# Moving the W_proj ternarization ahead of the attention rows, and a finer wait between transposes

**Profile.** How to read it: one execution, slowest core, us unless ns; L and a number is a source line. 1 busy time by engine, 2 the same in 40 slices (tenths; PEclk the granted TensorE clock), 3 DMA queues, 4 the chain that set the end, 5 groups by cost and what they waited for, 6 DMA issues and landing times.

```text
span 4158.5 us, 67468 instructions; the slowest of 8 cores (4149.8 to 4158.5 us)
## 1 busy us (share of the span) xinstructions
PE 2981.6 (72%) x22164; PEld 1986.6 (48%) x22164; DVE 2375.1 (57%) x5973; ACT 868.2 (21%) x2127; POOL 93.8 (2%) x180
## 2 busy tenths in 40 slices
PE   0002104198989898989898989898989898989897
PEld 0002004065656565656565656565656565656564
DVE  4558284256565656565656565555555565656544
ACT  1110042022222222222222222222222222222211
POOL 0000210200000000000000000000000000000000
PEclk9999999999999999999999989999999898989898
DMA  3335363000000000000000000000000000000000
GB/s 122 106 117 183 56 199 121 6 6 21 1 21 1 21 1 21 1 21 1 21 1 21 1 21 1 21 1 21 1 21 1 21 1 21 1 21 1 11 1 11
DMA packets 38408, 130.28 MB, mean 31 GB/s; under 512 B 7216, under 2 KB 7344, under 8 KB 38064
## 3 DMA queue, kind: packets, MB, share of 16 engines
q1 hardware_dynamic: 18864, 67.22, 5.1%
q0 software_dynamic: 14592, 41.98, 3.4%
q10 hardware_dynamic: 4608, 16.78, 1.2%
HBM read 109.15 MB, written 16.78 MB: 30 GB/s over the span
## 4 chain that ended last, share of the span: by engine, by line
PE 64%; DVE 12%; DMA 8%; issue 5%; ACT 5%; ACTq 2%; DVEq 2%; POOL 1%; SPq 0%; POOLq 0%
PE fc_ps L619 31%; PE proj_ps L223 29%; DMA x1s<-wpT 5%; DVE cols L51 3%; PE trp_ps L605 3%; ACT l2t_t L51 3%; ACTq L50 2%; DVEq L50 2%; DVE bnp L51 2%; DMA l2t_t<-svb 1%; DMA l2t_t<-vb 1%; DVE rrq L51 1%; DVE gps_t L51 1%; DVE l2t_t L51 1%; DVE x1s L51 1%
## 5 line engine op out<-in xcount | busy, mean ns | idle before, releaser
L619 PE MATMUL fc_ps<-l2t_t,qf_t 128*128 128x256 bf16 x12288 | 1460.6, 277 | 14.1 <-ACT l2t_t L51 14.1
L223 PE MATMUL proj_ps<-qp_t,gps_t 128*128 128x512 bf16 x6144 | 1409.4, 379 | 64.3 <-DVE gps_t L51 64.1
L619 PEld LDWEIGHTS fc_ps<-l2t_t,qf_t 128*128 128x128 bf16 x12288 | 1219.1, 99 | 278.1 <-issue 16.7
L223 PEld LDWEIGHTS proj_ps<-qp_t,gps_t 128*128 128x128 bf16 x6144 | 596.7, 98 | 697.5 <-issue 82.9
L51 ACT ACTIVATE g<-fc_ps 128x256 f32<-128x256 f32 x512 | 197.1, 385 | 2174.7 <-PE fc_ps L619 2035.9
L51 DVE TENSOR_TENSOR S<-S,g 128x256 f32<-128x256 f32 x496 | 211.1, 426 | 575.7 <-ACT g L51 572.9
L605 PE MATMUL trp_ps<-identb,l2t_t 128*128 128x128 bf16 x768 | 150.8, 260 | 344.0 <-ACT l2t_t L51 324.0
L605 PEld LDWEIGHTS trp_ps<-identb,l2t_t 128*128 128x128 bf16 x768 | 79.4, 103 | 415.8 <-issue 406.6
L51 ACT ACTIVATE l2t_t<-trp_ps 128x128 bf16<-128x128 f32 x768 | 213.2, 278 | 234.3 <-PE trp_ps L605 199.0
L51 DVE TENSOR_TENSOR rrq<-g,gps_t 128x256 f32<-128x256 f32 x512 | 217.8, 425 | 41.4 <-issue 4.2
L51 DVE TENSOR_TENSOR gps_t<-rrq,gps_t 128x256 bf16<-128x256 f32 x512 | 217.5, 425 | 39.5 <-issue 1.8
(11 more groups left out here) (115 smaller groups left out, 1540.3 us busy)
## 6 DMA issues: line engine op xcount, KB each, us to landing
xs<-x SPq DMA_DIRECT2D x64, 512.0 KB, 4.1
xs<-wfcT SPq DMA_DIRECT2D x64, 512.0 KB, 4.9
x1s<-wpT ACTq DMA_DIRECT2D x32, 512.0 KB, 3.9
x1s<-wpT POOLq DMA_DIRECT2D x32, 512.0 KB, 4.7
out<-x1s POOLq DMA_DIRECT2D x32, 512.0 KB, 2.9
x1s<-wvT POOLq DMA_DIRECT2D x8, 512.0 KB, 4.7
x1s<-woT POOLq DMA_DIRECT2D x8, 512.0 KB, 4.4
l2t_t<-svb POOLq DMA_DIRECT2D x48, 0.2 KB, 16.8
```

Source lines behind the costliest of these rows:

```text
L223: last = tensor.matmul(out=proj_ps[tg][:, 512 * hh:512 * hh + 512], lhsT=gps[jj % 2][s][:, 128 * tg:128 * tg + 128], rhs=qp[jj][:, 512 * h ...
L619: last = tensor.matmul(out=fc_ps[j % 2][:], lhsT=qf[d][:, 128 * j:128 * j + 128], rhs=l2t[i % 2][s][d][:], start=(s == 0 and d == 0), stop ...
```

**Old kernel.**

| what | value |
|---|---|
| time, median of 3 | 4163.73 us (4162.43 to 4164.25) |
| profiled execution, its own time | 4160.08 us |
| its span, slowest core | 4158.5 us (cores 4149.8 to 4158.5) |
| PE, DVE, ACT busy share | 72%, 57%, 21% |
| mean granted clock | 0.936 |
| load xs<-wfcT, issue to landing | 4.9 us (median of 64) |
| load x1s<-wpT from GpSimd's queue | 4.7 us (median of 32) |

**Task.**

```python
x = x + attn(_layernorm(x), w_qkv, w_o)     # softmax over an axis of size 1: all weights are 1
x = x + ffn(_layernorm(x), W_fc, ln_w, ln_b, W_proj)

# attn: values = sum over the sequence of v, the same row for every position; then w_o
# ffn:
def _absmean_core(W):
    gamma = jnp.mean(jnp.abs(W)) + EPS
    Ws = W / gamma
    Wq = jnp.sign(Ws) * jnp.minimum(jnp.round(jnp.abs(Ws)), 1.0)   # -1, 0 or 1
h = jnp.einsum('btd,hd->bth', x, absmean(W_fc))
h = gelu(h); h = layernorm(h, ln_w, ln_b)
return jnp.einsum('bth,dh->btd', h, absmean(W_proj))
```

**Modification.** Three things are done. First, gamma of W_proj is computed right after the sweep over x, with small tiles of its own (gcol). Second, the second read of W_proj is issued by ScalarE instead of GpSimd, directly after the sweep; the second Sign result goes into a slice of qf as bf16 instead of U or V as float32, and VectorE adds all 32 pairs after the attention split instead of within the loop that makes qf. Third, before a transpose with ql >= 2 TensorE waits for ss_trev of ql - 1 (the eviction of the transpose two back); before, an even ql waited for both evictions and an odd one for none.

```diff
--- before.py
+++ after.py
@@ -151,6 +151,9 @@
         raccf = col(); raccp = col()
         rtmp = col()
         raccb = [svb[s][:, 0:1] for s in range(3)]
+        gcol = sb("gcol", (128, 8), BF16)
+        raccbp = [gcol[:, s:s + 1] for s in range(3)]
+        gambp = [gcol[0:1, 4 + s:5 + s] for s in range(3)]
         gamr = rrq2[0:1, 226:227]; gamr2 = rrq2[0:1, 227:228]
         gamb = [svb[s][0:1, 1:2] for s in range(3)]
         rcg = [col() for k in range(2)]
@@ -341,13 +344,6 @@
                                          in_=ab[s][:, 2 * c + b:2 * c + b + 1],
                                          allow_slow_non_contiguous=True).then_inc(A_rows[k % 2], 16)
             if do_b:
-                for p in range(32):
-                    if p >= 2:
-                        gpsimd.wait_ge(B_qp, p - 1)
-                    else:
-                        gpsimd.wait_ge(B_scanp, 31 + p)
-                    gpsimd.dma_start(out=x1s[2 + p % 2][:],
-                                     in_=wpTg[p, :, :]).then_inc(B_x2p[p % 2], 16)
                 gpsimd.wait_ge(B_uv, 1)
                 gpsimd.wait_ge(st_attS, 6)
                 for m in range(2):
@@ -408,15 +404,23 @@
                         scalar.inc(ss_trevA, 1)
             if do_b:
                 for k in range(32):
+                    if k < 2:
+                        scalar.wait_ge(B_scanp, 31 + k)
+                        scalar.dma_start(out=x1s[2 + k % 2][:],
+                                         in_=wpTg[k, :, :]).then_inc(B_x2p[k % 2], 16)
                     scalar.wait_ge(B_x2p[k % 2], 16 * (k // 2 + 1))
                     if k == 0:
-                        scalar.wait_ge(B_g3, 2)
-                    scr = U if k % 2 == 0 else V
+                        scalar.wait_ge(B_g3, 1)
+                    p2 = qf[k // 4][:, 1024 * (k % 4):1024 * (k % 4) + 1024]
                     scalar.activation(out=qp[k][:], in_=x1s[2 + k % 2][:], func=AF.Sign,
                                       scale=rcg[1][:], bias=mhalf[:])
-                    scalar.activation(out=scr[:], in_=x1s[2 + k % 2][:], func=AF.Sign,
+                    scalar.activation(out=p2, in_=x1s[2 + k % 2][:], func=AF.Sign,
                                       scale=rcg[1][:], bias=phalf[:])
                     scalar.inc(B_sgp, 1)
+                    if k + 2 < 32:
+                        scalar.wait_ge(B_sgp, k + 1)
+                        scalar.dma_start(out=x1s[2 + k % 2][:],
+                                         in_=wpTg[k + 2, :, :]).then_inc(B_x2p[k % 2], 16)
             if do_main:
                 for tg in range(2):
                     scalar.wait_ge(sv_stat, tg + 1)
@@ -492,11 +496,28 @@
                                              rhs=identb[:], start=(s_ == 0),
                                              stop=(s_ == 2), skip_group_check=True)
                     last.then_inc(st_trA, 1)
+            if do_b:
+                tensor.wait_ge(B_g1, 1)
+                last = None
+                for s in range(3):
+                    last = tensor.matmul(out=fc_ps[0][0:1, 0:1], lhsT=ones_col[:],
+                                  rhs=raccbp[s], start=(s == 0), stop=(s == 2),
+                                  skip_group_check=True)
+                last.then_inc(st_g1, 1)
+                tensor.wait_ge(B_g2, 1)
+                last = None
+                for s in range(3):
+                    last = tensor.matmul(out=fc_ps[1][:, 0:1], lhsT=ones_row[:],
+                                  rhs=gambp[s], start=(s == 0), stop=(s == 2),
+                                  skip_group_check=True)
+                last.then_inc(st_g2, 1)
             first = True
             for d in range(8):
                 tensor.wait_ge(A_wvsplit, d + 1)
                 if d == 0:
                     tensor.wait_ge(A_sv, 1)
+                    if do_b:
+                        tensor.wait_ge(B_g3, 1)
                 last = None
                 for e in range(8):
                     for sw in range(3):
@@ -541,19 +562,18 @@
                     last.then_inc(st_attS, 1)
             if not do_b:
                 return
-            for m in range(2):
-                tensor.wait_ge(B_g1, m + 1)
-                last = None
-                for s in range(3):
-                    last = tensor.matmul(out=fc_ps[0][0:1, 0:1], lhsT=ones_col[:], rhs=raccb[s][:],
-                                  start=(s == 0), stop=(s == 2), skip_group_check=True)
-                last.then_inc(st_g1, 1)
-                tensor.wait_ge(B_g2, m + 1)
-                last = None
-                for s in range(3):
-                    last = tensor.matmul(out=fc_ps[1][:, 0:1], lhsT=ones_row[:], rhs=gamb[s][:],
-                                  start=(s == 0), stop=(s == 2), skip_group_check=True)
-                last.then_inc(st_g2, 1)
+            tensor.wait_ge(B_g1, 2)
+            last = None
+            for s in range(3):
+                last = tensor.matmul(out=fc_ps[0][0:1, 0:1], lhsT=ones_col[:], rhs=raccb[s][:],
+                              start=(s == 0), stop=(s == 2), skip_group_check=True)
+            last.then_inc(st_g1, 1)
+            tensor.wait_ge(B_g2, 2)
+            last = None
+            for s in range(3):
+                last = tensor.matmul(out=fc_ps[1][:, 0:1], lhsT=ones_row[:], rhs=gamb[s][:],
+                              start=(s == 0), stop=(s == 2), skip_group_check=True)
+            last.then_inc(st_g2, 1)
             tensor.wait_ge(B_lnw, 1)
             tensor.wait_ge(B_qp, 32)
             first = True
@@ -598,8 +618,8 @@
                         tensor.wait_ge(ss_trevA, 15 + ql)
                     elif i >= 1 and ql < 2:
                         tensor.wait_ge(ss_trS, 4 * (i - 1) + 3 + ql)
-                    elif ql % 2 == 0:
-                        tensor.wait_ge(ss_trev, 48 * i + ql)
+                    else:
+                        tensor.wait_ge(ss_trev, 48 * i + ql - 1)
                     tg_, d_ = Bl // 8, Bl % 8
                     lhs = l2t[i % 2][s_][d_][:, 128 * tg_:128 * tg_ + 128]
                     tensor.matmul(out=trp_ps[ql % 2][:], lhsT=lhs,
@@ -691,6 +711,21 @@
                         vector.reduce_sum(out=svc[:, 2 * d + b:2 * d + b + 1],
                                           in_=ACC[:, 128 * d:128 * d + 128], axis=AX)
                     vector.inc(A_accred, 1)
+            if do_b:
+                _split3(vector, raccp[:], raccbp[0], raccbp[1], raccbp[2],
+                        rr1s[:, 0:1], rr2s[:, 0:1])
+                vector.inc(B_g1, 1)
+                vector.wait_ge(st_g1, 1)
+                vector.tensor_copy(out=gamr[:], in_=fc_ps[0][0:1, 0:1])
+                vector.tensor_scalar(out=gamr[:], in0=gamr[:], scalar1=1.0 / float(D * H),
+                                     scalar2=QEPS, op0=OP.mult, op1=OP.add)
+                vector.reciprocal(out=gamr2[:], in_=gamr[:])
+                _split3(vector, gamr2[:], gambp[0], gambp[1], gambp[2],
+                        rr1g[:], rr2g[:])
+                vector.inc(B_g2, 1)
+                vector.wait_ge(st_g2, 1)
+                vector.tensor_copy(out=rcg[1][:], in_=fc_ps[1][:, 0:1])
+                vector.inc(B_g3, 1)
             _split3(vector, svc[:], svb[0][:], svb[1][:], svb[2][:], rr1s[:], rr2s[:])
             vector.inc(A_sv, 1)
             for d in range(8):
@@ -732,32 +767,36 @@
             vector.tensor_copy(out=acols[:], in_=fc_ps[1][:, 0:16])
             _split3(vector, acols[:], ab[0][:], ab[1][:], ab[2][:], rr1s[:], rr2s[:])
             vector.inc(A_attnsplit, 1)
+            if do_b:
+                for t in range(32):
+                    vector.wait_ge(B_sgp, t + 1)
+                    p2 = qf[t // 4][:, 1024 * (t % 4):1024 * (t % 4) + 1024]
+                    vector.tensor_tensor(out=qp[t][:], in0=qp[t][:], in1=p2, op=OP.add)
+                    vector.inc(B_qp, 1)
             for b in range(2):
                 vector.wait_ge(st_attS, 3 * (b + 1))
                 vector.tensor_copy(out=ATT[b][:], in_=proj_ps[0][:])
                 vector.inc(A_attevac, 1)
             if not do_b:
                 return
-            for m in range(2):
-                racc = raccf if m == 0 else raccp
-                _split3(vector, racc[:], raccb[0][:], raccb[1][:], raccb[2][:],
-                        rr1s[:, 0:1], rr2s[:, 0:1])
-                vector.inc(B_g1, 1)
-                vector.wait_ge(st_g1, m + 1)
-                vector.tensor_copy(out=gamr[:], in_=fc_ps[0][0:1, 0:1])
-                vector.tensor_scalar(out=gamr[:], in0=gamr[:], scalar1=1.0 / float(D * H),
-                                     scalar2=QEPS, op0=OP.mult, op1=OP.add)
-                vector.reciprocal(out=gamr2[:], in_=gamr[:])
-                _split3(vector, gamr2[:], gamb[0][:], gamb[1][:], gamb[2][:],
-                        rr1g[:], rr2g[:])
-                vector.inc(B_g2, 1)
-                vector.wait_ge(st_g2, m + 1)
```

(22 more changed lines are left out.)

**After the run.** Run time went down by 4.9%.

The changed kernel takes 3958.03 us (median; before 4163.28 us). The ratio is 0.9508, 95% interval 0.9498 to 0.9518: 205 us less. In some executions of most of these kernels one die, at times both, ran at a lower clock and the time was longer: medians are over all executions, ratios and their intervals over the undisturbed ones, and one trace is of a slowed execution (idle waits in GpSimd's program), of which only the sweep is read, where every core's granted clock is 1.00.

The account below looks back on a forecast made before the run. It took a serial load, VectorE and TensorE chain to bound the part before the iterations, and transpose round trips through two PSUM buffers between them: 4164 - 124 - 29 - 44 + 15 + 3, given as 3987 us, range 3955 to 4030.

Parts of the forecast that it names:

- minus 124 us: Transposes between iterations: each buffer waiting only for itself saves 0.35 us on 22 pairs an iteration, 124 us in all.
- tied to the statistics: First two transpose pairs of each iteration: claimed to gain nothing, leaving 22 pairs to save 0.35 us each.
- minus 29 for the qf loop: Stage of 529 to 679 us: without W_proj's load and add, 3.7 to 3.9 us a tile against 4.7.
- minus 44 for TensorE's sums: TensorE sums of 679 to 724 us run beside the preceding loop instead of after it, saving 44 us.
- plus 15 for contention: Stage of 320 to 442 us: third load stream nearly fills DMA engines, VectorE waits for weights; 15 us, 5 to 35.
- plus 3 for row transfers: VectorE's idle time of 442 to 529 us: the adds fit, but disturbed row transfers cost 3 us.
- strongest way to the other side: Third stream doubles the 122 us stage, transposes stay at 1.19 us a pair: about 4213 us; slower given 0.02.

**Why the forecast held, and where its sum was off.**

The forecast was 3987 us, range 3955 to 4030, and faster with a chance of 0.96. The time is 3958 us: direction and range are right, but the gain is 205 us and not 177, and the time lies near the low end.

**The main cause is the finer wait between transposes.** Before, an even transpose waited for the evictions of both PSUM buffers, so the next two matmuls could start only when both evictions were done, and a pair took 1.18 to 1.19 us. With each buffer waiting only for its own eviction, the loop of one buffer is what counts: 0.40 us from matmul to eviction, 0.28 us of eviction and 0.14 us back to TensorE, 0.82 us, while the other buffer's loop runs in its shadow. The forecast had worked this out as 0.83 us from three rows of the kernel before, and put minus 124 us on it. The kernel before with the finer wait alone took 4019.43 us; a kernel with as many wait instructions but the old order took 4141.57 us, so the order alone won 122 us. (The forecast's own terms, 7.7 us in each of 15 iterations and 7.5 in the first, add up to 123.) In 21 of an iteration's 24 pairs the time went from 25.0 to 17.4 us. The first pairs, of which the forecast set two aside as tied to the statistics, gained little: behind the third, TensorE waits 3.26 us (3.10 before) while ScalarE serves the statistics. The granted clock behaves as before: 0.50 in most of the transposes (the level of 1.2 GHz), where TensorE waits between them, and in the first fc matmuls behind them, then 1.00 (2.4 GHz) again. With fewer us at the low level the mean rose from 0.936 to 0.948.

**A second effect comes with the same edit, and the sum had no term for it.** The edit adds 368 wait instructions to TensorE's program. With those instructions in place but unable to hold anything up, the kernel took 4141.57 us, 22 us less than the original. By the traces' mean over the cores, 18.5 of 19.2 us come from the sweep over x at the start: its W_proj loads land in 3.3 us instead of 3.9, 32 times. The four programs that carry the waits on TensorE have the short sweep (the changed kernel, the finer wait alone, the idle waits, and the changed kernel without the second loads of W_proj); the original, the one that only changes the queue, the one with only the moved work, and the one with the same 368 waits in GpSimd's program (67836 instructions like the one with idle waits on TensorE, ratio 0.9998) have the long one. Why TensorE's program changes the speed of loads that run while TensorE stands idle is open. It may be where instructions or tensors come to lie in memory; no run here varies that, only this one number of waits was tried, and nothing found in the two traces' first 290 us names it. This is the step that failed: the forecast took for granted that a stage whose code is the same keeps its time. Of the 29 us by which the forecast missed, this makes 19 to 22; 2 more are a slip in its adding up, since its terms give 4164 - 124 - 29 - 44 + 15 + 3 = 3985 us.

**The moved W_proj work** was forecast at minus 55 us net (minus 29 for the qf loop, minus 44 for TensorE's sums, plus 15 for contention, plus 3 for row transfers). With the coarse wait put back, the changed kernel took 4103.27 us, 60 us less than the kernel before. By terms, from the two traces:

- The loop that makes qf lost 33 us against 29. It took 116.1 us for 32 tiles, 3.63 a tile, against a forecast of 3.7 to 3.9 from a load of 4.9 us and 3.0 us of work over two buffers (half of that sum is 3.95). With one stream of loads instead of two the loads took 3.8 us, not 4.8, and the DMA share is 0.47, not 0.67.
- TensorE's sums over qp left the path: minus 43.5 us against 44. They now run within the qf loop, which holds 43 us of TensorE work.
- Contention in the stage that splits w_v and w_o was forecast at plus 15 (5 to 35) and came to 17.8: with three streams the DMA share is 0.89 at 278 GB/s, against 0.60 at 194 with two. With the third stream's loads left out of the changed kernel the stage fell from 140 to 122 us and the kernel by 19 us. The Trainium skill says, in "DMA: Bandwidth & Descriptors", section "Issuing engines are not separate DMA queues", that transfers started by different engines share the same 16 DMA engines; by that, giving the stream a queue of its own wins no room, and these numbers agree.
- The adds cost nothing on the path, and are shorter than in the forecast: 0.69 us each against 1.23 us, because the second operand is now bf16 as well. The Trainium skill gives that condition in "VectorE: DVE Perf Modes", section "What auto-detection actually checks" (a packed mode when every tensor is 16-bit with unit step); this case's trace agrees. The 3 us for disturbed row transfers did not show: the stretch of the attention rows became 4.4 us shorter, since the gamma of W_proj left it (3.7 us were added where it went).

**The forecast's strongest way to the other side**, a doubled weight stage and transposes that stay at 1.19 us a pair, did not come about in either half: the stage grew by 15%, and a pair takes 0.82 us.

**What to carry to other kernels.**

When two buffers are used in turn, make each use wait only for the release of its own buffer; a wait for both turns two loops that could overlap into one, and the price can be read from three rows (work to release, release, release to work). Work moved into an idle engine's time still brings its loads along, so look at the DMA share of the stage it moves to: here the share was 0.60, and a third stream was worth it, since it cost 18 us and freed 77 elsewhere. When a difference shows up in a stage whose code has not changed, make a control that changes the program but not what it does before giving it to a cause.

**What the runs showed of the hardware that was not expected.**

- 368 wait instructions that hold nothing up, in TensorE's program behind the sweep, go with faster loads in the sweep: 3.3 us instead of 3.9 for 512 KB, ratio 0.9937 (0.9913 to 0.9961) on the whole kernel. In GpSimd's program the same number gives 0.9998. The cause is open.
- Two streams of loads, then three: the DMA share went from 0.60 to 0.89 and the rate from 194 to 278 GB/s, and the stage became 15% longer, with the DMA engines 0.89 and not 1.00 busy.
- An add of two bf16 tiles of 128x1024 into bf16 takes 0.69 us, with one operand in float32 1.23 us.
